# The second mixer's matrix product, formed inside the last 16 expert slots of a two-layer adaLN network

**Trace summary.** One profiled execution on the slowest core, in us unless ns is written; L12 is line 12 of the kernel. 1 busy time (PEld: TensorE's weight loads), 2 busy tenths in 40 slices (PEclk: granted clock), 3 DMA queues, 4 the chain that ended last, 5 costly groups with the idle time before them and its releaser, 6 DMA issues. The chain is left out here.

```text
span 1978.9 us, 25564 instructions
## 1 busy us (share of the span) xinstructions
PE 1818.4 (92%) x8236; PEld 1425.4 (72%) x8236; DVE 1209.8 (61%) x2176; ACT 732.1 (37%) x1433; POOL 685.8 (35%) x697
## 2 busy tenths in 40 slices
PE   8989999999999999987559898989889999999996
PEld 5556888888888888866347676667768778787784
DVE  4557666666666666686754343647555657475664
ACT  2434455545455554533102232354522222213220
POOL 1435121212122112210343655432444436435442
PEclk9999999999999999998759998988999999999998
DMA  6221454535353546420386998700011001001011
GB/s 240 78 72 61 139 160 138 157 121 158 106 174 89 184 106 191 118 80 27 106 279 189 327 263 253 174 24 11 27 32 49 11 28 49 32 5 53 6 54 42
DMA packets 101121, 218.44 MB, mean 110 GB/s; under 512 B 8640, under 2 KB 33232, under 8 KB 99504
## 3 DMA queue, kind: packets, MB, share of 16 engines
q1 hardware_dynamic: 78848, 168.70, 27.0%
q0 software_dynamic: 11584, 28.97, 6.4%
q10 hardware_dynamic: 10608, 19.74, 3.0%
HBM read 126.02 MB, written 91.37 MB: 110 GB/s over the span
## 5 line engine op out<-in xcount | busy, mean ns | idle before, releaser
L1752 DVE RECIPROCAL rr<-rr 128x256 f32<-128x256 f32 x128 | 218.8, 1731 | 4.7 <-ACT num L1216 4.7
L747 PE MATMUL bank<-hT,W1b 128*128 128x512 f32 x512 | 209.0, 408 | 13.8 <-DVE hh L2005 13.8
L747 PE MATMUL bank<-W1a,hT 128*128 128x512 f32 x512 | 209.5, 409 | 3.4 <-DVE hT L1666 3.4
L748 PE MATMUL bank<-hT,W1b 128*128 128x512 f32 x512 | 204.5, 399 | 0.0
L749 PE MATMUL bank<-hT,W1b 128*128 128x512 f32 x512 | 204.5, 399 | 0.0
L749 PE MATMUL bank<-W1a,hT 128*128 128x512 f32 x512 | 201.9, 394 | 0.0
L748 PE MATMUL bank<-W1a,hT 128*128 128x512 f32 x512 | 201.1, 393 | 0.0
L2131 POOL TENSOR_TENSOR x<-x,tmp 128x512 f32<-128x512 f32 x64 | 101.3, 1582 | 269.7 <-DVE tmp L1744 269.7
L2005 DVE TENSOR_TENSOR hh<-hh,bank 128x512 f32<-128x512 f32 x64 | 43.4, 686 | 194.7 <-PE bank L749 165.3
L1777 DVE SCALAR_TENSOR_TENSOR kt<-bank,kt 128x256 fp32r<-128x256 f32 x128 | 50.7, 396 | 164.6 <-ACT vt L1232 164.4
L2069 POOL TENSOR_TENSOR W<-stage,W 128x1024 fp32r<-128x1024 f32 x32 | 76.9, 2402 | 184.3 <-ACT W L1135 182.0
(11 more groups left out here) (274 smaller groups left out, 4496.0 us busy)
## 6 DMA issues: line engine op xcount, KB each, us to landing
hs_d<-bor SPq DMA_DIRECT2D x24, 1548.0 KB, 12.0
ws_d<-W SPq DMA_DIRECT2D x48, 512.0 KB, 6.2
WB<-ws_d SPq DMA_DIRECT2D x8, 3072.0 KB, 18.0
stage<-wa SPq DMA_DIRECT2D x32, 512.0 KB, 5.5
stage<-wbe SPq DMA_DIRECT2D x24, 512.0 KB, 4.3
stage<-wdn SPq DMA_DIRECT2D x24, 512.0 KB, 3.9
mw<-wmod SPq DMA_DIRECT2D x10, 1024.0 KB, 4.9
hg<-hs_d ACTq DMA_DIRECT2D x39, 258.0 KB, 5.6
```

Source lines behind the costliest of these rows:

```text
L747: pe.matmul(o, lhs(HI), rhs(HI), start=start, stop=False, **kw)
L748: pe.matmul(o, lhs(HI), rhs(LO), start=False, stop=False, **kw)
L1752: dve.reciprocal(rr[:, pair, h], rr[:, pair, h]).then_inc(r_rec, 1)
```

**Old kernel.**

- time, median of 3 runs: 1979.34 us (1975.15 to 1985.15)
- profiled execution, its own time: 1980.7 us
- its span: 1978.9 us
- mean granted clock of TensorE: 0.951
- PE (TensorE) busy: 1818.4 us, 92%
- DVE (VectorE) busy: 1209.8 us, 61%
- ACT (ScalarE) busy: 732.1 us, 37%
- POOL (GpSimd) busy: 685.8 us, 35%

**Reference program.**

```python
def _reference_tuple_inner(x, W_in, W_out, A_theta, B_real, B_imag, C_real, C_imag, norm_w):
    b, l, _ = x.shape
    xi = (x @ W_in.T).reshape(b, l, NC, D)[..., None]
    ct = jnp.cos(A_theta)
    st = jnp.sin(A_theta)
    rs = jnp.zeros((b, l, NC, D, DS), dtype=x.dtype)
    is_ = jnp.zeros_like(rs)
    bxr = B_real * xi
    bxi = B_imag * xi
    nr = ct * rs - st * is_ + bxr
    ni = st * rs + ct * is_ + bxi
    y = jnp.sum(C_real * nr - C_imag * ni, axis=-1)
    out = y.reshape(b, l, NC * D) @ W_out.T
    return (x + _rmsnorm(out, norm_w), nr, ni)
...
h = _layernorm(x, axis=-1) * (1 + ca) + sa
x = x + ga * _L1_attn_ref(h, L1_attn_W_in, L1_attn_W_out, L1_attn_A_theta, L1_attn_B_real, L1_attn_B_imag, L1_attn_C_real, L1_attn_C_imag, L1_attn_norm_w)
```

**Modification.** The products for M are spread over the last 16 of the 39 slots: two matmuls in each, after the third and fourth chunk of the slot's gate and up; slots 23 to 30 form row blocks 0 and 1 in the two `TAIL` banks, slots 31 to 38 blocks 2 and 3. ScalarE and VectorE split the first half at the head of slot 31 and the second half behind the last slot. The scaling of `mst` on ScalarE moves from slots 16 to 23 to slots 13 to 20, and the loads of `mst` go ahead of those of expert 2. `back` forms no product any more.

```diff
+M_AT = (SLOTS - 16, SLOTS - 8)
...
                 sp.wait_ge(tab_ready, 1)
-                load_expert(2)
                 for i in range(8):
                     sp.dma_start(mst[:, i, :], winout[i]).then_inc(m_loaded, 16)
+                load_expert(2)
                 load_expert(3)
...
                     if c == 1 and i + 1 < SLOTS:
                         rows_transpose(i + 1)
-                last.then_inc(gu_full, 1)
+                    if c in (2, 3):
+                        matrix_part(i, c - 2)
+                    if c == NC - 1:
+                        last.then_inc(gu_full, 1)
+
+            def matrix_part(i, j):
+
+                half = 0 if i < M_AT[1] else 1
+                ic = i - M_AT[half]
+                if ic < 0:
+                    return
+                if ic == 0 and j == 0:
+                    if half == 0:
+                        pe.wait_ge(m_scaled, 8)
+                    else:
+                        pe.wait_ge(m_lo, 2)
+                m = 2 * half + j
+                last = pe.matmul(TAIL[j][:, :], mst[:, ic, m * P:(m + 1) * P], mst[:, ic, 512:1024],
+                                 start=ic == 0, stop=ic == 7)
+                if ic == 7 and j == 1:
+                    last.then_inc(m_full, 1)
...
             def back():
-                pe.wait_ge(m_scaled, 8)
-                for half, banks in ((0, (0, 1)), (1, (4, 5))):
-                    if half == 0:
-                        pe.wait_ge(s_p, SLOTS)
-                    for ic in range(8):
-                        for j in range(2):
-                            m = 2 * half + j
-                            last = pe.matmul(bank[banks[j]][:, :], mst[:, ic, m * P:(m + 1) * P], mst[:, ic, 512:1024],
-                                             start=ic == 0, stop=ic == 7)
-                    last.then_inc(m_full, 1)
+                pe.wait_ge(m_hi, 4)
+                pe.wait_ge(m_lo, 4)
                 for b in range(2):
                     for half in range(2):
                         ln_transposes((2, b), half)
...
                 for i in range(SLOTS):
+                    if i == M_AT[1]:
+                        matrix_hi(0)
                     if i >= 1:
                         act_hi(i - 1)
...
-                    if 16 <= i < 24:
-                        if i == 16:
+                    ic = i - (M_AT[0] - 10)
+                    if 0 <= ic < 8:
+                        if ic == 0:
                             act.wait_ge(m_loaded, 16 * 8)
...
                 act_hi(SLOTS - 1)
+                matrix_hi(1)
+
+            def matrix_hi(half):
+                act.wait_ge(m_full, half + 1)
+                if half == 0:
+                    for b in (2, 3):
+                        act.wait_ge(sc_done[b], 16 * 2 * NT)
+                for j in range(2):
+                    act.activation(M[:, HI, 2 * half + j, :], TAIL[j][:, :], ACT.Copy).then_inc(m_hi, 1)
...
                 for i in range(SLOTS):
+                    if i == M_AT[1]:
+                        matrix_lo(0)
                     if i >= 1:
                         act_lo(i - 1)
...
                 weighted(SLOTS - 1)
+                matrix_lo(1)
```

More of the change, by code:

```diff
@@ L1345, in slots @@
                         rows_load(i + 4)
-                    if 16 <= i < 24:
-                        if i == 16:
+                    ic = i - (M_AT[0] - 10)
+                    if 0 <= ic < 8:
+                        if ic == 0:
                             act.wait_ge(m_loaded, 16 * 8)
-                        act.activation(mst[:, i - 16, 512:1024], mst[:, i - 16, 512:1024], ACT.Copy,
-                                       scale=kcoef[:, i - 16:i - 15]).then_inc(m_scaled, 1)
+                        act.activation(mst[:, ic, 512:1024], mst[:, ic, 512:1024], ACT.Copy,
+                                       scale=kcoef[:, ic:ic + 1]).then_inc(m_scaled, 1)
                 act_hi(SLOTS - 1)
+                matrix_hi(1)
[6 more added lines that the diff above has]
+                    act.activation(M[:, HI, 2 * half + j, :], TAIL[j][:, :], ACT.Copy).then_inc(m_hi, 1)
             def back():
@@ L1361, in back @@
                             .then_inc(dg_hi, 1)
[L1362 to L1367, removed]
+                ln_scaled(2, 0)
                 ln_out((2, 0), 0)
@@ L1958, in matrix_lo @@
                     dve.wait_ge(m_hi, m + 1)
-                    dve.tensor_tensor(M[:, LO, m, :], bank[((0, 1), (4, 5))[half][j]][:, :], M[:, HI, m, :].bitcast(F32),
+                    dve.tensor_tensor(M[:, LO, m, :], TAIL[j][:, :], M[:, HI, m, :].bitcast(F32),
                                       ALU.subtract).then_inc(m_lo, 1)
@@ L1965, in back @@
                 c_scales((2, 0))
-                matrix_lo(0)
                 c_stats(2, 1)
                 c_scales((2, 1))
-                matrix_lo(1)
             def step_c(b):
```

**Forecast.** The prediction took TensorE to bound the kernel around the change. Its terms, 14.7 - 7.4 + 1 + 3 - 3.7, summed to 7.6 us slower, taken as 1986 us, with a range of 1975 to 1996 us.

**Outcome.** Run time went up by 0.56%.

| | before | after |
|---|---|---|
| median, 15 runs each | 1982.15 us | 1992.67 us |
| lowest to highest | 1975.15 to 1985.15 us | 1985.40 to 2000.23 us |
| ratio, 95% interval | | 1.0056 (1.0042 to 1.0070) |
| span of the profiled execution | 1978.9 us | 1987.4 us |

The change makes the kernel 0.56% slower: 10.5 us by the medians, 8.5 us by the two spans.

A forecast was written before the change was run, and what follows sets the result against it.

The forecast's parts named there:

- a change within 0.5%: Whole kernel: time within 0.5% of before, chance 0.56; faster by over 0.5% had 0.14, slower 0.30.
- The slots grow by 14.7 us: Last 16 slots: the product costs its 27.63 us again, less 12.9 us of pauses and slow clock filled.
- The two long pauses: Last 16 slots: TensorE's waits for expert weights, 3.65 and 3.55 us, would be filled wholly.
- The pause of 2.36 us: Last 16 slots: a pause read as just after the first large hole; 1.7 us of it would be filled.
- The clock's share: Last 16 slots: granted clock falls after a hole; filling would win back an estimated 4 us.
- Behind the slots only 7.4 us come back: After the slots: transposes could begin at 1285.4, not 1292.8; the other 20.2 us become TensorE idle time.
- 1 us for a slow clock when the transposes begin: After the slots: TensorE's clock may be low after idling when transposes begin, adding an estimated 1 us.
- 3 us for the loads that meet the last scatter and the first gathers: Start of the slots: the earlier mst loads meet the last scatter and first gathers, adding an estimated 3 us.
- The pause of 3.71 us goes: Where the mst loads ran before: a 3.71 us pause should go once they precede the third expert's loads.
- The two load terms: Moved mst loads: 3 us added where they meet scatter and gathers, 3.7 us saved by a pause that goes.
- the other terms: Moved product: 14.7 us added in the slots, 7.4 us saved behind them, 1 us added for slow clock.
- The strongest way to the other side: Start and slots: earlier loads cost nothing, every pause and slow clock filled; another 8 to 12 us go, about 1976 us.

**Why the prediction was right in its direction and a little low in its size.**

The main cause of the measured 10.5 us: the product was moved from a place where TensorE would have waited anyway into one where TensorE had little time to spare. In the last 16 slots the 27.5 us of product made the stretch 13.2 us longer (91.52 to 104.72 us); behind the slots their removal shortened the path by 7.2 us (28.97 to 21.78 us). With the product alone moved, and the loads left in their old order, the kernel took 1988.99 us against 1982.87, 0.29% more (0.18 to 0.40). The second cause is the moved loads of the product's inputs: with the load order alone changed the kernel took 0.13% more (0.03 to 0.24), 2.6 us. The two together are 0.42%; the other 0.14% is within the intervals and has no cause shown.

The prediction was 7.6 us slower, and 1986 us; from its median before, 1979.34 us, its sum gives 1986.9. It held a change within 0.5% the likeliest, and the measured 0.56% lies just beyond that, in what it gave a chance of 0.30. Step by step:

- *The slots grow by 14.7 us: 27.63 less 12.9 that the product fills.* The trace has 13.2 us, with 14.3 filled. The two long pauses were filled as said. The pause of 2.36 us went wholly, where 1.7 us were allowed; it comes 23 us ahead of the first long pause and not behind it, as the prediction read it. The clock's share was 4.7 us, where 4 were estimated. The stretch is known to some 2 us only: in the trace of a kernel with the same slots as before, and 24 of the product's 32 matmuls left out behind them, it took 89.41 us, and against that one the growth is 15.3 us. So this term was right as far as the traces can tell. With the product in the slots and 24 of its 32 matmuls left out there, 11.3 us of this stretch went and two of the three pauses came back, so the effect is the matmuls' own.
- *Behind the slots only 7.4 us come back, as the transposes wait for the reloaded x.* Measured 7.2 us in the trace. With 24 of the 32 matmuls left out in the old place, 20.6 us of work, the same stretch became 7.3 us shorter, and TensorE stood idle for 13.14 us in front of the transposes.
- *1 us for a slow clock when the transposes begin.* The clock was low there (0.65 granted on average from the last down product to the transposes, against 1.00 before), and twelve transposes took 3.12 us. It cost nothing: from the first transpose to the mixer's first product it is 13.84 us after and 13.85 us before, as ACT's evacuation of the transposes sets the pace. The mixer's first products lost 0.5 us by the clock, but by its next transposes that was made up (32.63 us from the first transpose after, 32.66 before). This term should have been zero.
- *3 us for the loads that meet the last scatter and the first gathers.* This is the term that was mis-sized, and no row stood behind its 3 us: the first slot starts 7.0 us later behind the last scatter. The DMA engines were at a share of 1.03 there, in place of 0.41; the first gather was issued 5.3 us later behind the scatter, and its rows took 1.7 us more. With the loads held until rows were gathered, the first slot started after 6.95 us in place of 13.86, so the loads are the cause. The Trainium skill says, in "DMA: Bandwidth & Descriptors", section "Queues, rings and completion order", that each DMA engine takes turns between the queues that have work, packet by packet. The trace agrees in so far as scatter and gathers went on, slower, beside the loads; it does not show the turns themselves.
- *The pause of 3.71 us goes.* It became 1.93 us. The prediction took it to hang on the loads ahead of the weights; TensorE waited there for VectorE, which had waited 7.18 us for a gather of modulation rows, and 4.69 us after the change. In sum the slots up to the twenty-fourth became 4.5 us shorter, 2.6 us of idle time and 1.8 us of slow clock, so the term came near by other pauses. The same 127.5 us for these slots came with the load order changed alone, so the gain comes from the load order.
- The two load terms were -0.7 us in the prediction's sum and +2.5 us in the trace; the run of the load order alone has +2.6 us. They were 3.2 us too small together, and the other terms 2.3 us too large, so that the sum came within 0.9 us of the 8.5 us between the two spans: that it is so close is in part luck. A start that is not delayed would not have brought the 2.5 us back. With the loads held until the first rows were gathered the first slot began as early as before, and the kernel still took 1991.33 us, 0.48% more than the kernel before (0.31 to 0.65).
- *The strongest way to the other side: the earlier loads cost nothing, and more of the slow time in the slots is filled.* The slow time was filled as it says, no pause but the last 1.04 us is left in the last 16 slots and the clock is 1.00; but all of that is only the 14.3 us above, so there was nothing more to win. And the earlier loads did cost time at the start.

**What to carry to other kernels.**

Before work is moved off a stretch in which its engine is busy, ask what that engine would wait for there if the work were gone. Here the chain of reload, statistics and scaling ended 7.4 us ahead of the product, and this difference, not the product's 27.63 us, was the most that could be won. The place that receives the work pays its full time, less the pauses and the slow clock that it fills (27.5 less 14.3 us here), so the two differences have to be compared. A higher busy share is no gain in itself: in the last 16 slots TensorE's rose from 88% (80.93 of 91.52 us) to 99% (103.68 of 104.72 us), and the kernel became slower, as most of the same work, some 20 us, had been free where it stood. The Trainium skill, "Perfetto Trace Analysis", section "Optimization Strategies", names a high utilisation of the matmul engine as the general goal; this case measures it against the wait that the moved work had covered.

**What the runs showed of the hardware that was not expected.**

- 4 MB of loads, issued from 3.3 us ahead of the last scatter on, delayed the first gathered rows by 7.0 us. Holding the loads for the first gathers removed this delay, and longer pauses took the 7 us back: slot 24 began 141.29 us behind the last scatter and not 141.36, with TensorE idle for 14.5 us on the way in place of 8.3, and the DMA engines at a share of 0.91 in place of 0.85.
- Pauses of TensorE for weights cost more than their length. With 9.56 us of pauses filled, 14.3 us went in these traces, as the granted clock had fallen to 0.50 in the 5 us around the end of one of them and was 1.00 in the same slots when nothing paused.
- A gather of modulation rows, which only VectorE reads, held TensorE up for 3.71 us in the slots, where the DMA engines stood at a share of 1.05 from 1080 to 1100 us; VectorE had waited 7.18 us for it.
- After 20.11 us without work TensorE made twelve transposes in 3.12 us, where eight took 1.04 us right behind the product, half the speed per transpose, at a granted clock of 0.50 and of 1.00; the evacuation on ACT hid it all.
